# Linear attention's decayed levels on one operand tile of 64 rows per head, with a fused gate matrix and split decay sums

### What does this kernel compute?

```python
q = split(x @ Wq, dk) * dk ** (-0.5)
k = split(x @ Wk, dk)
v = split(x @ Wv, dv)
gk = jax.nn.log_sigmoid(x @ Wgk1 @ Wgk2 + bgk2) / GATE_LOGIT_NORMALIZER
gk = split(gk, dk)
def step(S, inp):
    q_t, k_t, v_t, g_t = inp
    S = S * jnp.exp(g_t)[:, None] + k_t[:, None] * v_t[None, :]
    return (S, q_t @ S)
...
g = (x @ Wg).reshape(b, n, h, dv)
o = o * jax.lax.rsqrt(jnp.mean(o * o, axis=-1, keepdims=True) + EPS) * g_norm_weight
o = o * (g * jax.nn.sigmoid(g))
return o.reshape(b, n, h * dv) @ Wo
```

### Which lines change?

The gate's two weight matrices are multiplied with each other on the chip (`w_fused`), after the mean of each column of the first has been taken off in the attention's loop. The gate logits come from the residual before its normalisation, and the scale and bias are put on afterwards. The gates are split into a high and a low part of a rounded type, and the decay sums are two products of that type in place of one of full float32. Queries and keys lie side by side in one tile `qk`; one multiplication per level and pair takes the right half's queries and the left half's keys and writes one tile `sides`. Each head's level is a product over its own 64 rows of `sides` with itself. Each bank of decay sums gets one exponential. The order of the projections on TensorE changes with it, and eight products that only keep TensorE busy ahead of the transposes (`warm(8, 7)`) become two behind them.

```diff
@@ -136,8 +136,10 @@
         w_lo = keep("w_lo", [P, LH, D + E])
         w_loT = keep("w_loT", [P, DC, LH * LDV])
         w_rc = keep("w_rc", [P, DC, E])
-        w_gk1 = keep("w_gk1", [P, DC, LR])
         w_gk2 = keep("w_gk2", [32, LH * LDK])
+        w_gkT = xn[0:LR]
+        gk_bias = x2
+        gk_mean = keep("gk_mean", [32, 2])
         w_route = keep("w_route", [P, DC, E])
         b1 = keep("b1", [P, E, FC])
         b2 = keep("b2", [P, E // 2, D])
@@ -186,19 +188,20 @@
 
 
         lin = ExitStack()
-        lqT = alloc(lin, "lqT", [P, 2, 2, P])
-        lkT = alloc(lin, "lkT", [P, 2, P])
-        lowT = alloc(lin, "lowT", [32, P])
+        qk = alloc(lin, "qk", [P, 2, 2 * (P + LEVELS[0])])
         gate = alloc(lin, "gate", [P, 4, LH * LDK])
         lv = alloc(lin, "lv", [P, LH * LDV])
         silu = alloc(lin, "silu", [P, LH * LDV])
-        decay_p1 = alloc(lin, "decay_p1", [P, 4, P])
-        decay_rest = alloc(lin, "decay_rest", [P, 2, NL - 4, P])
-        kx = alloc(lin, "kx", [P, 2, NL, P])
-        qx = alloc(lin, "qx", [P, 2, NL, 2, P])
+        gate_h = alloc(lin, "gate_h", [P, 2, P], F32R)
+        gate_l = alloc(lin, "gate_l", [P, 2, P], F32R)
+        spans = alloc(lin, "spans", [P, NL * P], F32R)
+        loT = alloc(lin, "loT", [P, 4, P])
+        sides = alloc(lin, "sides", [P, 2, NL, P])
+        fused_room = sides[:].rearrange("p j l t -> p (j l t)")
+        w_fused = fused_room[:, 0:DC * D].rearrange("p (c n) -> p c n", c=DC)
+        x1T = fused_room[:, DC * D:DC * D + DC * P].rearrange("p (c t) -> p c t", c=DC)
         att = alloc(lin, "att", [P, LH, P])
-        lo = qx[:].rearrange("p j n r t -> p (j n r t)").rearrange("p (k d) -> p k d", d=LH * LDV)
-        loT = decay_p1
+        lo = sides[:].rearrange("p j n t -> p (j n t)").rearrange("p (k d) -> p k d", d=LH * LDV)
         lstat = alloc(lin, "lstat", [P, 4, LH])
         lin.close()
 
...
@@ -439,8 +445,10 @@
             sp.dma_start(w_lg[:], chunked("lWg")).then_inc(ld_lin, 16)
             sp.dma_start(w_lo[:, :, 0:D], chunked("lWo")).then_inc(ld_lin, 16)
             sp.dma_start(w_loT[:], chunked("lWoT")).then_inc(ld_lin, 16)
-            sp.dma_start(w_gk1[:], chunked("Wgk1")).then_inc(ld_lin, 16)
-            sp.dma_start(w_gk2[0:LR + 1], a["Wgk2b"]).then_inc(ld_lin, 16)
+            sp.wait_ge(xnT_psum, 1)
+            sp.dma_start(w_gkT, a["Wgk1T"]).then_inc(ld_lin, 16)
+            sp.dma_start(w_gk2[0:LR], a["Wgk2"]).then_inc(ld_lin, 16)
+            sp.dma_start(gk_bias[:], in_each_row("bgk2")).then_inc(ld_lin, 16)
             sp.dma_start(w_route[:], chunked("wg")).then_inc(ld_lin, 16)
             for n in range(4, B * NC):
                 load_ctx(n)
...
@@ -518,17 +526,9 @@
                     nc.gpsimd.tensor_copy(ones_b[:], ones).then_inc(triangle_ready, 1)
 
                     pool.wait_ge(wo_psum, 1)
-                    nc.gpsimd.memset(lowT[:], 1.0).then_inc(zero_ready, 1)
-                    nc.gpsimd.memset(lqT[:], 0.0).then_inc(zero_ready, 1)
+                    nc.gpsimd.tensor_copy(spans[:], const[:, C_DECAY:C_DECAY + NL * P]).then_inc(spans_ready, 1)
                 if n == 1:
 
-                    pool.wait_ge(lk_ready, 1)
-                    for pair, first, last in ((1, 0, 4), (0, 4, NL), (1, 4, NL)):
-                        pool.wait_ge(dec_copy, 1 if first == 0 else 2)
-                        dec = decay_p1[:] if first == 0 else decay_rest[:, pair]
-                        nc.gpsimd.tensor_tensor(kx[:, pair, first:last], dec,
-                                                lkT[:, pair].unsqueeze(1).broadcast_to([P, last - first, P]),
-                                                ALU.mult).then_inc(kx_pool, 1)
 
                     pool.wait_ge(ms_ready, 1)
...
@@ -631,39 +631,42 @@
                          ps[:, mix_bank(half, g)].rearrange("p (h q) -> p h q", q=S), mixT_last)
 
 
+            act.wait_ge(fused_psum, 1)
+            copy(w_fused, ps[:, 6].rearrange("p (c n) -> p c n", c=DC), fused_ready)
+            act.wait_ge(x1T_psum, 1)
+            copy(x1T, ps[:, 4, 0:DC * P].rearrange("p (c t) -> p c t", c=DC), x1T_ready)
             act.wait_ge(xnT_psum, 2)
             copy(xnT[:], ps[:, 0, 0:DC * P].rearrange("p (c t) -> p c t", c=DC), xnT_ready)
-            act.wait_ge(logit_psum, 1)
-            link(nc.scalar.activation(gate[:, 0], ps[:, 3, D:2 * D], ACT.Abs))
-            link(nc.scalar.activation(gate[:, 1], gate[:, 0], ACT.Exp, scale=-1.0))
-            nc.scalar.activation(gate[:, 2], gate[:, 1], ACT.Ln, bias=1.0).then_inc(gln_ready, 1)
-
+            for pair in range(2):
+                half = slice(pair * P, (pair + 1) * P)
+                act.wait_ge(logit_ready, pair + 1)
+                link(nc.scalar.activation(gate[:, 0, half], gate[:, 3, half], ACT.Abs))
+                link(nc.scalar.activation(gate[:, 1, half], gate[:, 0, half], ACT.Exp, scale=-1.0))
+                nc.scalar.activation(gate[:, 2, half], gate[:, 1, half], ACT.Ln, bias=1.0).then_inc(gln_ready, 1)
+
+            def decay_exp(bank):
+                nc.scalar.activation(ps[:, bank], ps[:, bank], ACT.Exp, scale=1.0 / GATE_NORM).then_inc(dec_ready, 1)
+
+            act.wait_ge(dec_psum, 1)
+            decay_exp(6)
             act.wait_ge(qk_psum, 1)
-            copy(lkT[:], ps[:, 5, 0:2 * P].rearrange("p (j t) -> p j t", j=2), lk_ready)
-
-            def decay_exp(dst, bank, done):
-                nc.scalar.activation(dst, ps[:, bank], ACT.Exp, scale=1.0 / GATE_NORM).then_inc(done, 1)
-
-            act.wait_ge(dec_psum, 1)
-            decay_exp(ps[:, 6], 6, dec_ready)
+            copy(qk[:, :, 0:P], ps[:, 5, 0:2 * P].rearrange("p (j t) -> p j t", j=2), lk_ready)
             act.wait_ge(dec_psum, 2)
-            decay_exp(decay_p1[:].rearrange("p l t -> p (l t)"), 7, dec_copy)
-            decay_exp(ps[:, 7], 7, dec_ready)
+            decay_exp(7)
             act.wait_ge(dec_psum, 3)
-            decay_exp(decay_rest[:].rearrange("p j l t -> p (j l t)"), 2, dec_copy)
-            decay_exp(ps[:, 2], 2, dec_ready)
+            decay_exp(3)
             act.preload_act_table_set("exp_and_others")
+            act.wait_ge(g_psum, 1)
+            nc.scalar.activation(silu[:], ps[:, 2], ACT.Tanh, scale=0.5).then_inc(gtanh_ready, 1)
...
@@ -833,6 +836,11 @@
                     link(V.tensor_scalar(null_two[:], null_kt[:], UNIT, None, ALU.mult))
                     V.scalar_tensor_tensor(out=null_two[DH:P], in0=null_kt[DH:P], scalar=UNIT, in1=null_two[DH:P],
                                            op0=ALU.mult, op1=ALU.subtract).then_inc(nk_ready, 1)
+                if u == NU - 2:
+                    dve.wait_ge(ld_lin, 16 * 10)
+                    link(V.tensor_reduce(gk_mean[0:LR, 0:1], w_gkT, AX.X, ALU.add))
+                    link(V.tensor_scalar(gk_mean[0:LR, 1:2], gk_mean[0:LR, 0:1], 1.0 / D, None, ALU.mult))
+                    V.tensor_scalar(w_gkT, w_gkT, gk_mean[0:LR, 1:2], None, ALU.subtract).then_inc(gk_centred, 1)
                 if g == G - 1 and n + 1 < B * NC:
                     high_ctx(n + 1)
...
@@ -859,60 +867,65 @@
 
 
             dve.wait_ge(wo_psum, 1)
+            V.tensor_copy(x1[:, 0:D], ps[:, 2, 0:D]).then_inc(x1_ready, 1)
             norm_stats(1, ps[:, 2, 0:D])
+            dve.wait_ge(fused_psum, 1)
             normalise(1, xn[:], ps[:, 2, 0:D]).then_inc(xn_ready, 1)
-            V.tensor_copy(x1[:, 0:D], ps[:, 2, 0:D]).then_inc(x1_ready, 1)
-            dve.wait_ge(low_psum, 1)
-            dve.wait_ge(zero_ready, 2)
-            V.tensor_copy(lowT[0:LR], ps[0:LR, 3, 0:P]).then_inc(low_ready, 1)
-            dve.wait_ge(colsum_psum, 1)
-            V.scalar_tensor_tensor(out=w_rc[:], in0=ps[:, 4, 0:E].unsqueeze(1).broadcast_to([P, DC, E]), scalar=-1.0 / D,
+            dve.wait_ge(logit_psum, 1)
+            for pair in range(2):
+                half = slice(pair * P, (pair + 1) * P)
+                V.scalar_tensor_tensor(out=gate[:, 3, half], in0=ps[:, 3, D + pair * P:D + (pair + 1) * P],
+                                       scalar=stat[:, 1, 9:10], in1=gk_bias[:, half], op0=ALU.mult,
+                                       op1=ALU.add).then_inc(logit_ready, 1)
+
+            def split_gate(pair):
+                half = slice(pair * P, (pair + 1) * P)
+                dve.wait_ge(gln_ready, pair + 1)
+                link(V.scalar_tensor_tensor(out=gate[:, 3, half], in0=gate[:, 3, half], scalar=0.0, in1=gate[:, 2, half],
+                                            op0=ALU.min, op1=ALU.subtract))
+                link(V.tensor_copy(gate_h[:, pair], gate[:, 3, half]))
+                low_part(gate_l[:, pair], gate[:, 3, half], gate_h[:, pair]).then_inc(g_ready, 1)
+
+            split_gate(0)
+            dve.wait_ge(lq_psum, 1)
+            V.tensor_scalar(qk[:, :, P:2 * P], ps[:, 1, 0:2 * P].rearrange("p (j t) -> p j t", j=2), LDK ** -0.5, None,
+                            ALU.mult).then_inc(lq_ready, 1)
```

(249 more changed lines are left out.)

### Where does the old version spend its time?

One profiled execution on the slowest core, in us unless ns is written; L12 is line 12 of the kernel. 1 busy time (PEld: TensorE's weight loads), 2 busy tenths in 40 slices (PEclk: granted clock), 3 DMA queues, 4 the chain that ended last, 5 costly groups with the idle time before them and its releaser, 6 DMA issues.

```text
span 206.1 us, 4175 instructions
## 1 busy us (share of the span) xinstructions
PE 193.1 (94%) x1642; PEld 148.0 (72%) x1644; DVE 143.2 (69%) x253; ACT 118.7 (58%) x223; POOL 35.1 (17%) x43
## 2 busy tenths in 40 slices
PE   7797999899999999999999999999998799999991
PEld 2597789788998899988998767857685244645560
DVE  2359989889897999989978699634872927214313
ACT  2479789878977798778977645006532322322300
POOL 2196004031050220401302000020401300000001
PEclk9999999999999999999999999999999999999999
DMA  6996397992002030010000896999999500000000
GB/s 200 368 333 123 112 248 231 303 319 102 3 13 92 0 102 3 0 54 0 5 0 2 266 388 180 380 378 379 379 378 378 161 0 3 0 0 0 3 2 25
DMA packets 19668, 30.46 MB, mean 148 GB/s; under 512 B 1969, under 2 KB 13634, under 8 KB 19650
## 3 DMA queue, kind: packets, MB, share of 16 engines
q1 hardware_dynamic: 19506, 30.14, 44.2%
q10 hardware_dynamic: 144, 0.07, 0.1%
HBM read 30.07 MB, written 0.13 MB: 147 GB/s over the span
## 4 chain that ended last, share of the span: by engine, by line
PE 59%; issue 21%; DVE 12%; DMA 3%; ACT 2%; POOL 2%; SPq 1%; POOLq 0%; ACTq 0%
PE ps L1054 36%; PE ps L1088 6%; DVE keys L765 4%; DMA mixT<-in_Wq 3%; PE ps L1130 2%; PE ps L1144 2%; DVE ex_l L725 2%; DVE ex_sum L787 1%; PE ps L1277 1%; DVE q_two L756 1%; PE ps L1244 1%; PE ps L1116 1%; PE ps L1325 1%; PE ps L1154 1%; PE ps L1260 1%
## 5 line engine op out<-in xcount | busy, mean ns | idle before, releaser
L765 DVE SCALAR_TENSOR_TENSOR keys<-ps,keys 64x512 f16<-64x512 f32 x64 | 44.1, 689 | 2.2 <-ACT keys L584 0.2
L584 ACT ACTIVATE keys<-ps 64x512 f16<-64x512 f32 x64 | 37.9, 592 | 1.8
L1054 PE MATMUL ps<-ctxT_h,w_k_h 128*128 128x256 f32 x128 | 37.8, 295 | 0.5 <-DVE keys L765 0.5
L1054 PE MATMUL ps<-ctxT_h,w_k_l 128*128 128x256 f32 x128 | 36.2, 282 | 0.0
L1054 PE MATMUL ps<-ctxT_l,w_k_h 128*128 128x256 f32 x128 | 36.1, 282 | 0.0
L725 DVE TENSOR_TENSOR ex_l<-ps,ex_h 128x512 fp32r<-128x512 f32 x32 | 22.0, 687 | 9.1 <-ACT ps L607 9.0
L606 ACT ACTIVATE ex_h<-ps 128x512 fp32r<-128x512 f32 x32 | 19.0, 595 | 15.0 <-PE ps L1088 14.8
L1054 PE MATMUL ps<-ex_h,ctx_h 128*128 128x512 f32 x64 | 25.4, 398 | 0.0
L1054 PE MATMUL ps<-ex_l,ctx_h 128*128 128x512 f32 x64 | 25.1, 392 | 0.0
L1054 PEld LDWEIGHTS ps<-ctxT_h,w_k_h 128*128 128x128 f32 x128 | 24.4, 191 | 1.0 <-issue 0.9
L1054 PE MATMUL ps<-ex_h,ctx_l 128*128 128x512 f32 x64 | 24.9, 389 | 0.0
(11 more groups left out here) (193 smaller groups left out, 263.8 us busy)
## 6 DMA issues: line engine op xcount, KB each, us to landing
w<-in_fc1T SPq DMA_DIRECT2D x8, 1024.0 KB, 12.5
w<-in_fc SPq DMA_DIRECT2D x8, 1024.0 KB, 12.3
stage_t<-in_ctxT SPq DMA_DIRECT2D x8, 256.0 KB, 3.0
stage_n<-in_ctx SPq DMA_DIRECT2D x8, 256.0 KB, 2.6
mixT<-in_Wq SPq DMA_DIRECT2D x2, 512.0 KB, 4.7
w_k_stage<-in_Wk SPq DMA_DIRECT2D x4, 256.0 KB, 6.3
w_v<-in_Wkv SPq DMA_DIRECT2D x1, 1024.0 KB, 7.3
w_out<-in_Wout SPq DMA_DIRECT2D x1, 1024.0 KB, 10.2
```

The lines of the kernel that those rows point to most:

```text
L584: nc.scalar.activation(keys[rows, u % 2, PK * i:PK * (i + 1), r], full[rows].rearrange("p (j n) -> p j n", j=PK), ACT.Copy, scale=UNIT).th ...
L765: V.scalar_tensor_tensor(out=keys[other, u % 2, PK * i:PK * (i + 1), r], in0=ps[mine, K_BANK + kp % 2].rearrange("p (j n) -> p j n", j=PK) ...
L1054: last = MM(dst, lhs[i], rhs[j], start=start and m == 0, stop=stop and m == len(parts) - 1)
```

### What were the times without the change?

| what | us |
| --- | --- |
| median of three runs | 207.89 (207.77 to 207.9) |
| the profiled execution | 207.87 |
| its span | 206.1 |
| TensorE matmul busy | 193.1 (94%) |
| VectorE busy | 143.2 (69%) |
| ScalarE busy | 118.7 (58%) |
| GpSimd busy | 35.1 (17%) |
| TensorE's share of the chain that ended last | 59% |

### What did the forecast say?

It took TensorE's fixed order in linear attention as the bound: the fold ends 2.1 us earlier, the rest moves along, and centring gives back 0.2 us. It forecast 205.9 us, range 204.3 to 208.0.

### Did it help?

Run time stayed within half a per cent, down by 0.46%.

The changed kernel took 206.86 us (median of 13 runs, 206.19 to 207.83), beside 207.90 us before in the same comparison (13 runs). The ratio is 0.9954, with a 95% interval of 0.9938 to 0.9969. It is about 1.0 us faster, where 2.0 us were forecast. The profiled span fell from 206.1 to 204.9 us.

The account below looks back on a forecast made before the run.

Parts of the forecast that it names:

- the bound by TensorE: In the 25 us of linear attention before the router, TensorE's fixed instruction order, nearly without a gap, sets the end.
- the fold's end: Router's fold, last on TensorE's chain in linear attention: to end near 151.1 us instead of 153.16, 2.1 us earlier.
- The way to the decayed tiles: Ahead of the levels: first exponential ends near 141.4 us, first decayed tile near 142.1, last near 145.5 instead of 147.3.
- Products over 64 rows: TensorE's levels, 48 instructions for 24: if halves of rows run side by side, they cost the old 3 us.
- The way to the other side: Levels on TensorE: halves of rows do not overlap, 2.5 us more, kernel ends near 208.6 us; chance of slower 0.18.
- Its 5 to 6 us for 48 instructions: TensorE's levels at the old 0.11 to 0.14 us per instruction: 5 to 6 us instead of 3.
- The centring of the gate matrix in the attention loop: Taking off the gate matrix's column means in the attention loop: gives back some 0.2 us of the gain.

### Why was the prediction half right?

The kernel became 1.0 us faster (206.86 us beside 207.90, ratio 0.9954, interval 0.9938 to 0.9969). The main cause is the split of the decay sums into two passes of the rounded type: they took 1.58 us of TensorE in place of 2.79 us. With whole float32 sums put back alone, the ratio was 0.9996 (0.9974 to 1.0018). The prediction had 2.0 us. It had the direction and the bound by TensorE right. It failed at the fold's end, for which it left out the price of going back and forth between products over 64 rows and products over 128.

- **What bounds the stage.** The prediction said that TensorE's fixed order, nearly without a gap, sets the end. That held: from the first query product to the end of the router's fold the chain is TensorE alone, with one pause of 0.13 us before the change and none after. A kernel that took every exponential twice left the stretch from the first product of keys and queries to the fold's end at 9.27 us, so the single exponentials save no time here.
- **The way to the decayed tiles.** The first exponential was forecast to end near 141.4 us and ended at 141.51 (143.01 before). The first decayed tile was to come near 142.1 us and was worked on from 142.30 to 142.59. The last was to come near 145.5 us and came at 144.77, as twelve tiles took 2.47 us and not 3.4. These times are close, but the prediction let the end hang on them, and it did not: TensorE came to the first level at 143.19 us, 0.6 us after the first tile was done, held by its own instructions. The shorter sums paid because they are TensorE's own work.
- **The fused gate matrix.** It takes 1.23 us of small products off the chain behind the normalised tokens, and 0.12 us come off the query and key products. It brings the router's column sums (0.45 us) into that part of the chain, and the part before it grows by 0.86 us (from the end of the output product to the first product over normalised tokens it is 3.90 us in place of 3.04). Together that is a gain of 0.04 us, so by the two traces it is worth nearly nothing; no run undid it alone. The products that only keep TensorE busy around the transposes became three in place of ten with it; the granted clock was 1.00 from 134 to 154 us before and after, so this cost no clock.
- **Products over 64 rows.** The prediction held that halves of rows run side by side as halves of columns do, so that twice as many level instructions cost what the old ones did. The cost came out so: with the levels put next to each other, the 48 instructions took 2.63 us, 0.055 us each, where the 24 old ones took 2.93 us. A new instruction has 64 columns and an old one 128, so these times alone do not prove that two run at once. The products of keys and queries settle it: they too are over 64 rows, with 128 columns each, and two of them, one for each half of the rows, start 0.007 us apart and the next two 0.11 us later, where one old level instruction of 128 columns over all rows took 0.11 us by itself. The level instructions start in such pairs at the same pace. The way to the other side that it named, no overlap, did not come about. (Its 5 to 6 us for 48 instructions at 0.11 to 0.14 us should read 5.3 to 6.7.)
- **The step that failed: the fold's end near 151.1 us.** The prediction put the levels between the halves of the gate projection and the values, gave each projection its old 0.86 us, and stated the end without adding its terms up to it. It had no price for the passes between products over 64 rows and products over 128. The changed kernel makes five of them behind its first levels. Each of the three projections that follow levels took 1.05 or 1.06 us, and each of the two groups of 16 level instructions that follow a projection took 1.04 us, where 16 in an unbroken row take 0.88. That is 0.9 us, and the fold ended at 151.98 us, 0.88 us late. The order of the same instructions was varied to test it: two passes from the first product of keys and queries to the fold's end gave 8.59 us, six (as changed) 9.27, eight 9.63. With the two passes alone, the ratio to the kernel before was 0.9889 (0.9862 to 0.9917), where the change as made has 0.9954.
- **The price stood in the trace of before.** The gate's second small product, over 17 rows, took 0.62 us there for two instructions of 256 columns, and between products over 128 rows two such took 0.43 us. The difference, 0.19 us, is the size of the price that the prediction lacked.
- **The centring of the gate matrix in the attention loop** was put at 0.2 us. The output product ended at 134.40 us after and 134.53 before, so no cost is seen; over the changed kernel and its variants that time lies anywhere from 134.18 to 134.71 us, and so small a cost cannot be told. The prediction's own terms, 2.1 us less 0.2, come to 206.0 us and not to 205.9.

The Trainium skill, in "TensorEngine Tiling (Array Packing)" under "Key Properties", says that tiles operate independently and that a change of tiling mode, other than a change of tile, drains TensorE. The traces agree with both: level instructions on the two halves of rows start 0.007 us apart, and a pass costs 0.17 to 0.18 us. By that rule the five passes stood to be counted from the diff, before anything ran.

Where the price arises can be read from the changed kernel's trace, instruction by instruction. The first instruction of a projection behind levels starts 0.10 us later than the pace of the levels would have it, and its weights begin to load only then. Its second instruction starts 0.53 us after the first, not 0.43. Behind a projection the levels lose 0.14 us in the same way at their start. Together that is 0.34 us for two passes. Four added products of 8 columns over 128 rows, put between the levels, make eight passes, and they made the levels 0.81 us longer than the same products over 64 rows did, 0.10 us for each pass. Such a product is a single instruction and has no second one to come late, which may be why these passes were cheaper; no run tests that.

### What carries over to other kernels?

When products over half of the rows are mixed with products over all of them in one chain, count the passes between the two kinds, and group the instructions by kind as far as their inputs allow. Ahead of a chain that one engine fills without a gap, price a change only by the instructions that it takes off that engine: here the shorter sums were the gain, and fewer exponentials and shorter ways elsewhere were not. Where the profile shows the same instruction at two lengths, look at what stands before each of them.

### What did the runs show of the hardware?

- Two float32 products over 64 rows each, in the two halves of the rows and, here, in different banks of PSUM, run at once: two instructions of 128 columns start 0.007 us apart and the next two 0.11 us later, which is the time that one such instruction over 128 rows takes. 48 instructions of 64 columns took 2.63 us.
- A pass between those and products over 128 rows cost 0.17 to 0.18 us in this chain. At a pass the first weights of the next kind were not loaded ahead of time, as they were between products of one kind (0.43 us ahead between two projections).
- With tiny products over 128 rows between the levels, the granted clock was 1.00 from 143 to 147 us, fell to 0.56 and 0.59 in the two stretches of 2 us behind that (0.50 from 148 to 150 us, which is the lower level, 1.2 of 2.4 GHz) and was 1.00 again from 151 us. TensorE was recorded as busy throughout. The two halves of the gate projection, of two instructions each, took 1.60 and 1.71 us there, against 1.06 and 0.86 at the full clock. With the same tiny products over 64 rows the clock stayed at 1.00. Each is one profiled execution, and what made the clock fall was not tried.
